# A retention and FFN block on eight cores: TensorE transposes, loads on one queue, a shorter last pipeline with its norm on GpSimd

## What was changed

- The transposes of x, of k (chunk by chunk) and of the second norm's output move from DMA to TensorE (against an identity), each with a ScalarE eviction; the first norm's scale and shift are applied in that eviction in place of VectorE. `USE` lists the order in which three PSUM banks are taken.
- All loads but the small constants go to SyncE's queue in the order of need, some with waits before them. The decay tables are made on ScalarE by `Exp` instead of being loaded.
- v of chunk c+1 is computed during the scores of chunk c, two q groups of the next block during the last chunk of blocks 1 and 2.
- Last stage: the FFN trails by up to two pairs; GpSimd makes xn and the later parts of the group norm's affine, and before that the FFN's gated weights. The output projection has 3 PSUM banks where it had 4.

```diff
+ # TensorE
+ def keys_turned(c):
+     i = bank("kt", c, 0)
+     b, ci = divmod(c, 4)
+     if ci == 0: t.wait_ge(S["v_k"], 8 * b + 8)
+     for jj in range(8):
+         mm = t.transpose(pAb[i][:, 128 * jj:128 * (jj + 1)],
+                          kT[:, 512 * jj + 128 * ci:512 * jj + 128 * (ci + 1)], ident[:])
+     mm.then_inc(S["t_A"], 1)
  for b in range(NB):
+     for r in range(2 if b >= 2 else 0, 8): group("q", b, r)
+     for r in range(8): group("k", b, r)
+     values(4 * b, 0); values(4 * b, 1)
      for ci in range(4):
          c = 4 * b + ci
+         if c < NCH - 1: keys_turned(c)
          scores(c, 0)
-         group(b, 2, 2 * ci)
+         if ci < 3: values(c + 1, 0)
+         elif b in (1, 2): group("q", b + 1, 0)
          scores(c, 1)
-         group(b, 2, 2 * ci + 1)
+         if ci < 3: values(c + 1, 1)
+         elif b in (1, 2): group("q", b + 1, 1)
          attend(c)
+         if b in (1, 2) and ci in (1, 2):
+             rows_turned(b + 1, 2 * ci - 2); rows_turned(b + 1, 2 * ci - 1)
+         if b == 0 and ci == 3:
+             for g in range(4): rows_turned(1, g)
...
+ for p in range(NP + 2):
+     if p < NP: oproj(2 * p, 0)
+     if 1 <= p <= NP: x2_turned(2 * p - 2)
+     if p < NP: oproj(2 * p, 1)
+     if p >= 2: ffn_g(p - 2)
+     if 1 <= p <= NP: x2_turned(2 * p - 1)
+     if p < NP: oproj(2 * p + 1, 0)
+     if p >= 2: ffn_out(p - 2, 0)
+     if 1 <= p <= NP: ffn_s(p - 1)
+     if p < NP: oproj(2 * p + 1, 1)
+     if p >= 2: ffn_out(p - 2, 1)
  # ScalarE
+ def kt_evac(c):
+     a.wait_ge(S["t_A"], made("kt", c, 0))
+     if c >= 2: a.wait_ge(S["t_U"], c - 1)
+     a.copy(ktm[c % 2][:], pAb[USE["kt", c, 0] % 3]).then_inc(S["a_kt"], 1)
+ def ht_evac(c):                      # last stage
...
+     a.copy(dst, pT.rearrange("p (d t) -> p d t", d=8)).then_inc(S["a_ht"], 1)
  # SyncE, in order
+ x_load 0..3; m_load 0..15; w_load 0..23      # m: modulation slices, 5 buffers
+ x_load 4..7 (after weight pieces 19..22); m_load 16..20
+ x_load 8..11; m_load 21..29; x_load 12..15; m_load 30..39
+ grow, gabc; m_load 40..47; x again 0..3; winf, woutf, gbbc; wo 0..7
+ last stage: x again, stores
  # GpSimd, after the block loop's v_cb
+ winb[dc] = winf[dc] * cb1[dc]                # x8
+ wo[jj] = wot[jj % 2] * gabc                  # x8, 128x1024
+ woutg = woutf * gbbc; dg[j] = id2 * W2[j]    # 1 and x8
+ y_affine(1, jj)                              # x8, 128x512
+ for c in range(NCH):
+     g.wait_ge(S["v_rho"], 4 + c + 1)
+     if c >= 4: g.wait_ge(S["t_T"], c - 3)
+     g.tensor_scalar(xn[c % 4][:], x2[c % 8], rho[:, c:c + 1], nb[:, c:c + 1], ALU.mult, ALU.add)
+     if c < 8:
+         for jj in range(2 * (c % 4), 2 * (c % 4) + 2): y_affine(2 + c // 4, jj)
```

More of the change, by code:

```diff
@@ L84, in build_nc @@
     kT = A("kT", [128, 4096], BF16)
-    ktm = A("ktm", [128, 4096], BF16)
+    ktm = [A(f"ktm{i}", [128, D], BF16) for i in range(2)]
     vtm = [A(f"vtm{i}", [128, D], BF16) for i in range(2)]
@@ L269, in _ @@
                 x_stats(c, 1)
+            gemv()
+            x_rho(0)
+            for _ in range(7):
                 gemv()
@@ L272, in _ @@
             v.tensor_scalar_add(ca1[:], modc[:, 8:16], 1.0).then_inc(S["v_ca"], 1)
-            x_rho(0)
             for _ in range(8):
                 gemv()
[L276 to L281, removed]
+            v.wait_ge(S["a_tab"], 16)
             v.wait_ge(S["d_cst"], 16)
+            v.wait_ge(S["d_mask"], 16)
             for b in range(NB):
@@ L291, in _ @@
                     k_evac(b, jj)
[L292 to L297, removed]
+                    if b in (1, 2):
+                        x_stats(4 * (b + 1) + jj // 2, jj % 2)
+                if b in (1, 2):
+                    x_rho(b + 1)
                 if b == 2:
@@ L304, in _ @@
                     s_evac(c, 0)
-                    if b < 3 and ci == 3:
-                        for dc in range(4, 8):
-                            h_affine(b + 1, dc)
+                    if b >= 1 and ci < 3:
+                        for jj in range(3 * ci, min(3 * ci + 2, 8)):
+                            y_stats(jj, b - 1)
                     s_evac(c, 1)
[L309 to L313, removed]
+                    if b >= 1 and ci < 2:
+                        y_stats(3 * ci + 2, b - 1)
+                    if b == 0 and ci in (1, 2):
+                        for i in range(4 * ci, 4 * ci + 4):
+                            x_stats(4 + (i - 4) // 2, i % 2)
+                    if b == 0 and ci == 2:
+                        x_rho(1)
+                    if b == 0 and ci == 3:
+                        for _ in range(4):
                             gemv()
-                    if b < 3 and ci == 2:
-                        for dc in range(4):
-                            h_affine(b + 1, dc)
+                    if b in (1, 2) and ci >= 2:
+                        for _ in range(ci):
+                            gemv()
                     if b == 3 and ci == 0:
@@ L321, in _ @@
                         v.tensor_scalar_add(cb1[:], modc[:, 32:40], 1.0).then_inc(S["v_cb"], 1)
[L322 to L337, removed]
                 if b == 3:
@@ new lines, in _ @@
+            for c in range(4):
+                x_load(c)
+            for i in range(16):
+                m_load(i)
+            for i in range(24):
+                w_load(i)
+            for c in range(4, 8):
+                s.wait_ge(S[f"d_w{c - 1}"], 48)
+                x_load(c)
+            for i in range(16, 21):
+                m_load(i)
+            for c in range(8, 12):
+                x_load(c)
+            for i in range(21, 30):
+                m_load(i)
+            for c in range(12, 16):
+                x_load(c)
@@ new lines, in _ @@
+            for i in range(30, 40):
+                m_load(i)
+            s.wait_ge(S["v_g"], 8)
+            for i in range(2):
+                with nc.allow_non_contiguous_dma(reason="1024 numbers"):
+                    s.dma_start(grow_d[i:i + 1, :].rearrange("o (j p) -> (o p) j", p=128),
+                                gav[i][:]).then_inc(S["d_row"], 16)
+            s.wait_ge(S["d_row"], 32)
+            s.dma_start(gabc[:], grow_d[0:1, :].to_broadcast((128, D))
+                        ).then_inc(S["d_gabc"], 16)
@@ new lines, in _ @@
+            for i in range(40, 48):
+                m_load(i)
+            for c in range(4):
+                s.wait_ge(S["a_xn"], 13 + c)
+                s.dma_start(xt[c][:], x_d[128 * c:128 * (c + 1), :]).then_inc(S[f"d_x{c}"], 16)
+            s.wait_ge(S["v_mod"], 48)
+            s.dma_start(winf[:], win_d[:, :]).then_inc(S["d_win"], 16)
+            s.dma_start(woutf[0:65, :], woutb_d[:, :]).then_inc(S["d_wout"], 16)
+            s.dma_start(gbbc[0:65, :], grow_d[1:2, :].to_broadcast((65, D))
+                        ).then_inc(S["d_gbbc"], 16)
@@ new lines, in store @@
+            def store(c):
+                s.wait_ge(S["v_fin"], 2 * c + 2)
+                s.dma_start(out_d[128 * c:128 * (c + 1), :], x2[c % 8]
+                            ).then_inc(S[f"d_o{c % 8}"], 16)
+            for p in range(NP + 2):
+                if 2 * p + 4 < NCH:
+                    x_again(2 * p + 4)
+                if p >= 2:
+                    store(2 * p - 4)
+                if 2 * p + 5 < NCH:
+                    x_again(2 * p + 5)
+                if p >= 2:
+                    store(2 * p - 3)
@@ L509, in _, with bank @@
         def _(t):
-            def group(b, kind, r):
-                n = 24 * b + 8 * kind + r
+            last = {n: use for use, n in USE.items()}
+            nuse = [0]
+            def bank(*use):
+                n = nuse[0]
+                assert USE[use] == n
+                nuse[0] += 1
                 if n >= 3:
-                    sem, val = evacuated(n - 3)
+                    sem, val = evacuated(last[n - 3])
                     t.wait_ge(sem, val)
+                return n % 3
@@ L532, in group, with values @@
-                mm.then_inc(S["t_qkv"], 1)
+                    if kind == "q" and r == 0:
+                        t.wait_ge(S["a_h"], 8 * b + dc + 1)
+                    mm = t.matmul(pA[i][:], w[:, 1024 * r + 128 * dc:1024 * r + 128 * (dc + 1)],
+                                  hT[b % 2][:, 512 * dc:512 * (dc + 1)],
+                                  start=(dc == 0), stop=(dc == 7))
+                mm.then_inc(S["t_A"], 1)
+            def values(c, hf):
+                i = bank("v", c, hf)
+                b, ci = divmod(c, 4)
+                if c == 0:
+                    t.wait_ge(S["a_w"], 20 + 4 * hf)
+                for dc in range(8):
+                    mm = t.matmul(pA[i][:],
+                                  hT[b % 2][:, 512 * dc + 128 * ci:512 * dc + 128 * (ci + 1)],
+                                  wv[:, 4096 * hf + 512 * dc:4096 * hf + 512 * (dc + 1)],
+                                  start=(dc == 0), stop=(dc == 7))
+                mm.then_inc(S["t_A"], 1)
```

(187 more changed lines are left out.)

417 lines of the change are left out of this document (170 added, 247 removed).

## The computation

```python
mod = (silu(c) @ wmod).reshape(8, 6, 1, 1024)
sa, ca, ga, sb, cb, gb = mod[:, 0], ..., mod[:, 5]
ga, gb = [(2 * (g >= 0) - 1) * max(abs(g), 0.25) for g in (ga, gb)]
h = layernorm(x) * (1 + ca) + sa
q, k, v = h @ W_q.T, h @ W_k.T, h @ W_v.T            # 16 heads of 64
attn = (q k^T) * gamma_h ** (t - s) [t >= s] / 8     # no softmax
y = groupnorm(attn @ v)                              # per head, over 64 features and 2048 tokens
x = x + ga * (y @ W_o.T)
h = layernorm(x) * (1 + cb) + sb
s = h @ Win + bin                                    # 64 numbers per token
g = sum_h relu(s * W1 + b1) * W2 + b2                # 16 inner units for each of the 64
x = x + gb * (g @ Wout + bout)
```

## Where the time went without the edit

| | us |
|---|---|
| median of three runs | 492.38 (492.12 to 496.77) |
| profiled execution | 496.3, span of its slowest core 494.5 |
| spans of the eight cores | 473.1 to 494.5 |
| busy in the span: TensorE / VectorE / ScalarE / GpSimd | 318.1 / 287.0 / 146.5 / 60.5 |
| last cast of W_v ends, in the chain | 106.6 |
| last masked scores written | 347.4 |
| output projection starts | 361.4 |
| last VectorE instruction of the chain | 490.8 |
| granted TensorE clock, mean of the slowest core | 0.871 |

### One profiled run, no edit

How to read it: one execution, slowest core, us unless ns; L and a number is a source line. 1 busy time by engine, 2 the same in 40 slices (tenths; PEclk the granted TensorE clock), 3 DMA queues, 4 the chain that set the end, 5 groups by cost and what they waited for, 6 DMA issues and landing times.

```text
span 494.5 us, 6728 instructions; the slowest of 8 cores (473.1 to 494.5 us)
## 1 busy us (share of the span) xinstructions
PE 318.1 (64%) x2194; PEld 150.9 (31%) x2194; DVE 287.0 (58%) x559; ACT 146.5 (30%) x223; POOL 60.5 (12%) x90
## 2 busy tenths in 40 slices
PE   0000249508069998959961979988476959768563
PEld 0000113203035444524430434444332424334231
DVE  1468218129038688657870649877858575657432
ACT  1004243255114132410310330024102455525542
POOL 4000030004000001200000001557301000000000
PEclk9999987958669999979995889999768898889855
DMA  8999999999982128940299675594406486643433
GB/s 207 326 324 270 239 314 339 316 288 226 308 138 86 44 43 107 276 152 22 44 33 113 77 186 148 167 222 124 172 3 173 126 209 171 206 135 111 134 131 136
DMA packets 72237, 84.63 MB, mean 171 GB/s; under 512 B 54970, under 2 KB 54986, under 8 KB 71948
## 3 DMA queue, kind: packets, MB, share of 16 engines
q1 hardware_dynamic: 61420, 44.07, 38.4%
q0 software_dynamic: 10784, 40.13, 27.7%
HBM read 63.21 MB, written 8.40 MB: 145 GB/s over the span
## 4 chain that ended last, share of the span: by engine, by line
PE 42%; DMA 28%; DVE 13%; issue 8%; ACT 5%; SPq 3%; DVEq 0%; ACTq 0%
PE pA L523 17%; PE pA L528 9%; DMA ktm<-kT 8%; PE pA L629 7%; DMA mst<-wm 6%; DMA ybf<-wv 5%; DMA ybf<-wk 4%; DMA hT<-xn 3%; SPq L451 3%; DVE ybf L373 2%; DVE scr L183 2%; PE pS L546 2%; PE pS L641 2%; DMA ybf<-wq 2%; PE pY L572 1%
## 5 line engine op out<-in xcount | busy, mean ns | idle before, releaser
L523 PE MATMUL pA<-hT,wq_sb 128*128 128x512 bf16 x256 | 60.9, 401 | 65.6 <-ACT wq_sb L710 58.6
L183 DVE SCALAR_TENSOR_TENSOR scr<-mst,sil 128x1024 bf16<-128x1024 f32 x48 | 58.5, 1219 | 22.4 <-DMA mst<-wm 20.7
L238 DVE TENSOR_TENSOR stl<-pS,mask 128x512 bf16<-128x512 f32 x64 | 41.2, 685 | 51.9 <-PE pS L546 51.5
L523 PE MATMUL pA<-hT,wk_sb 128*128 128x512 bf16 x256 | 57.9, 387 | 17.4 <-DVE kT L227 17.4
L528 PE MATMUL pA<-wv_sb,hT 128*128 128x512 bf16 x256 | 67.3, 410 | 0.0
L629 PE MATMUL pA<-wq_sb,ybf 128*128 128x512 bf16 x192 | 53.9, 437 | 17.7 <-DVE ybf L373 11.7
L523 PEld LDWEIGHTS pA<-hT,wq_sb 128*128 128x128 bf16 x256 | 25.9, 102 | 98.8 <-issue 72.5
L732 ACT CAST vtm<-pA 128x512 bf16<-128x512 f32 x32 | 18.8, 586 | 106.7 <-PE pA L528 106.7
L791 POOL DMA_DIRECT2D mst<-wm x32 | 16.9, 528 | 217.8 <-DVE scr L183 217.8
L523 PEld LDWEIGHTS pA<-hT,wk_sb 128*128 128x128 bf16 x256 | 25.4, 99 | 49.2 <-issue 20.3
L217 DVE SCALAR_TENSOR_TENSOR qT<-pA,csts,qtab 128x512 bf16<-128x512 f32 x32 | 23.9, 748 | 22.8 <-PE pA L523 22.4
(11 more groups left out here) (86 smaller groups left out, 361.2 us busy)
## 6 DMA issues: line engine op xcount, KB each, us to landing
xt<-x POOLq DMA_DIRECT2D x32, 512.0 KB, 7.3
mst<-wm POOLq DMA_DIRECT2D x32, 512.0 KB, 10.2
mst<-wm SPq DMA_DIRECT2D x16, 512.0 KB, 12.4
ybf<-wq SPq DMA_DIRECT2D x8, 512.0 KB, 10.1
ybf<-wk SPq DMA_DIRECT2D x8, 512.0 KB, 20.2
ybf<-wv SPq DMA_DIRECT2D x8, 512.0 KB, 21.4
qtab<-wo POOLq DMA_DIRECT2D x8, 512.0 KB, 4.5
out<-wk_sb SPq DMA_DIRECT2D x8, 512.0 KB, 2.9
```

The source lines that it names most:

```text
L183: v.scalar_tensor_tensor(scr[:], mst[i % NM][:], 1.0, sil[:], ALU.mult, ALU.mult, accum_out=modc[:, k:k + 1]).then_inc(S["v_mod"], 1)
L238: v.tensor_mul(stl[c % 2][:, o:o + 512], pS[gg][:], mask[:]).then_inc(S["v_S"], 1)
L523: mm = t.matmul(pA[n % 3][:], w[:, 1024 * r + 128 * dc:1024 * r + 128 * (dc + 1)], hb_[:, 512 * dc:512 * (dc + 1)], start=(dc == 0), stop= ...
```

## Timing with the edit

Faster: a run takes 11.2% less time than it did.

The kernel takes 438.24 us (median of four runs) where the kernel before takes 494.57 us in the same set of runs: ratio 0.888, 95% interval 0.881 to 0.894. The prediction was 402 us with a range of 378 to 436 us: the direction was right, and the time lies 2 us above the range and 36 us above the estimate. One run of each kernel (472.08 us after, 502.29 us before) fell into a slower state of the chip and is left out of the ratio.

The account below looks back on a forecast made before the run. Loading, DMA transposes and the last stage's TensorE waits were taken as bounds. Loading and blocks to 265 us, group norm 13 to 15 and last stage 111 gave 390 us; 3% for stalls made 402 us, range 378 to 436.

Parts of the forecast that it names:

- reserve of 3%: Whole kernel: stalls the forecast could not see add 3% to 390 us, giving 402 us.
- Loading done at 79 us, 23 MB at 315 to 325 GB/s.: Load stage: 44 loads of 512 KB take about 73 us, so values start near 79 us instead of 106, about 27 gained.
- Four blocks of 512 tokens in 186 us (30, 55, 52, 49).: Blocks 0 to 3: from 79 us they end near 109, 164, 216 and 265 us, against 346.7 before.
- 2 to 4 us a block: Each block: time added for the transposes on TensorE and their ScalarE evictions.
- the 23 us for a block's chunks: Each block: its chunk phase costs about 23 us, taken from block 3's undisturbed one.
- 27.75: Each block: its projections cost 27.75 us, read from the profile before.
- about 5 us that the sum had for them: First block: 5 us added for its late hT.
- The chain stands 20.35, 16.83 and 19.12 us on transposes.: Chain of the kernel before: these waits on DMA transposes were the second of three kinds of bounding wait.
- Group norm 13 to 15 us.: Group norm, between the blocks and the last stage: keeps 13 to 15 us.
- Last stage 111 us, with the first xn 8 us late behind GpSimd's other work.: Last stage: 88 us plus 8 for the late first xn and a drain of 14 to 16, 111 us against 129.
- 88 plus 8: Last stage: 88 us at about 11 us of TensorE per pair, plus about 8 us for the late first xn.
- The way to a slower kernel, GpSimd passes of 5 us each.: Last stage: passes of 5 us, not 2.35, bind every pair; with loading no faster, 507 us; chance of slower 0.03.

## Review

### Why the prediction was right about the direction and 36 us too low

The kernel became 11% faster because three stages each lost about 20 us. Loading: fewer bytes stand ahead of the last weight. The trace before moved 31.5 MB up to 106 us at 297 GB/s, the trace after 24.9 MB up to 87 us at 286 GB/s; the rate did not rise. Putting 2.1 MB ahead of the modulation slices moved the last weight back by 6 to 7.5 us. Blocks: the waits on DMA transposes are gone; the old kernel with plain copies in their place lost 24 us, from 491.5 to 467.65 us, and between its profiled execution and that of the kernel before the four blocks lost 27 us. The change itself shows this gain in the first block, 17.0 us; in the second and third other work and another wait took its place. Last stage: about half of its 20.5 us is what the second norm costs in ScalarE's queue: with the norm put back there, and GpSimd otherwise paced as in the change, the stage takes 122.2 us instead of 112.6. What the shorter pipeline and the transposes on TensorE give of the other half was not separated; plain copies in place of the transposes made the old last stage no shorter (136.6 us, 133.1 before).

Term by term, the prediction summed to 390 us before its reserve of 3%, and the slowest core of the profiled execution after took 436.0 us:

- *Loading done at 79 us, 23 MB at 315 to 325 GB/s.* Measured 88.0 us. The step took the rate of the good slices for the whole stage. It missed 1.8 MB (broadcasts, small constants, first later loads), the slow first slice, and a hole of about 4 us that the change makes itself: the Exp passes for the decay tables stand ahead of the first norm's square root on ScalarE, and the reductions that free the load buffers wait 5.14 us behind it. With the Exp passes moved behind the norm the last weight landed 3.7 us earlier.
- *Four blocks of 512 tokens in 186 us (30, 55, 52, 49).* Measured 220.1 us (37.5, 61.7, 71.9, 49.0). This is the step that failed: 34 of the 46 us. It added up work per block, with parts of that work too small, and let nothing new bind. The largest single part is a wait: the two gates are stored as 2048 packets of 4 bytes, the store takes 19.3 us to land, and VectorE waited 10.9 us in block 2. Stored as 128 rows of 32 bytes per gate, the store took 1.9 us, block 2 fell from 71.9 to 62.1 us, and the kernel took 429.5 us. The kernel before has the same store, where the waits on transposes may have covered it. Block 1 has no such wait: TensorE was busy for 58.6 of its 61.7 us at a granted clock of 1.00. There the sum missed two groups of 8 matmuls of the next block's q projection that the change moves in (3.7 us); block 3, which gives two away, took the 49 us of the sum. The transposes cost TensorE 6.6, 4.6, 5.2 and 1.9 us in the four blocks, where 2 to 4 us a block stood for them and their evictions. And the 23 us for a block's chunks were read from the last block, up to its last masked scores: in the old kernel with plain copies for transposes, block 1 took 53.9 us, not 27.75 plus 23; and the 52 us for block 2 lie under even these two plus 2. An estimate from these, 53.9 + 4.6 + 3.7 = 62.2 us, comes near the 61.7 measured. In block 0, at a granted clock of 0.80, ScalarE's four norm passes hold up the eviction of k, for which TensorE stood 1.6 us; the eight evictions of hT before the next block took 5.5 us, about the 5 us that the sum had for them.
- *The chain stands 20.35, 16.83 and 19.12 us on transposes.* The chain charges a wait in full, however much other work ends inside it, and it is the chain of one core: the third wait is in the chain of two of the eight. With copies in place of all transposes, blocks 0, 1 and 2 lost 15.0, 7.1 and 8.5 us, 31 us together and not 56.
- *Group norm 13 to 15 us.* Measured 15.3 us: GpSimd's prepared weights run beside it, and three VectorE instructions on 128 x 8 numbers took 1.25, 1.42 and 2.19 us where such ones take 0.17.
- *Last stage 111 us, with the first xn 8 us late behind GpSimd's other work.* Measured 112.6 us, but made up otherwise. The sum ran to VectorE's last instruction, which began 108.9 us after the first output projection; the 3.7 us behind it stood in no term. The first xn started 0.2 us after its factors were ready, since a GpSimd pass costs 0.77 us (affine) or 1.20 us (xn) and not the 2.35 us of the two-input product; a pair takes 11.85 us, not 11, the last output projection ended 89.7 us after the first began (88 plus 8 in the sum), and the 19.2 us from there to VectorE's last instruction are longer than the 14 to 16 of the sum.
- *The way to a slower kernel, GpSimd passes of 5 us each.* It did not happen, by the same two durations.

### What to carry to other kernels

A wait in the chain is worth what the stage loses when that wait alone is taken away, and a cheap way to learn it is a kernel that does the same moves without the slow form (copies for transposes). Look at the chains of several cores before a wait is priced. When long waits go, look for what can bind next: here a store of 4-byte pieces. And a queue's order counts on every engine: a pass that only prepares something for later must not stand ahead of the one that frees the load buffers.

### What the runs showed of the hardware

A store of 2 x 1024 single numbers (4 KB each) took 19.3 us to land, and behind it VectorE stood 5.8 to 11.2 us on seven of the eight cores, in a wait for which the profile names no owner; as rows of 32 bytes it landed in 1.9 us, and no such wait is left on any core. How the store holds the engines up is open: the first 16 KB instruction packet behind it took 0.9 to 9.7 us by core (0.9 to 1.25 us with the rows), but some waits ended before that packet had landed, and the long waits are not those of the slow packets. The Trainium skill, "Runtime: NRT & Kernel Launch", section "Instruction fetch mechanics", calls the cost of crossing from one instruction block to the next mostly hidden. The kernel with the packed store agrees, with packets of 0.9 to 1.25 us and no wait behind them; whether the waits beside the 4-byte store are such fetches, no run here shows.

GpSimd's work can hold up a small VectorE instruction. In the kernel after, ahead of the first output projection (timeline):

```profile
318.70 1.42 DVE L371 TENSOR_TENSOR ga_a<-gsd,pack_sb 128x8 f32<-128x8 f32 x1
320.06 2.33 POOL L974 TENSOR_TENSOR sil<-mst 65x1024 bf16<-65x1024 f32 x1
320.23 2.19 DVE L373 TENSOR_TENSOR gtmp<-gms,ga_a 128x8 f32<-128x8 f32 x1
322.38 3.62 POOL L977 TENSOR_SCALAR sil<-csts,pack_sb 128x64 bf16<-128x64 f32 x8
322.53 0.18 DVE L375 TENSOR_TENSOR ga_b<-pack_sb,gtmp 128x8 f32<-128x8 f32 x1
```

The 2.19 us instruction ends as the GpSimd product of 2.33 us does, and the same kind of instruction takes 0.17 to 0.18 us where nothing holds it up. The Trainium skill, "SBUF — State Buffer", section "Who interferes with whom", says that a VectorE instruction with two inputs in SBUF and a GpSimd instruction that reads SBUF shut each other out for a whole instruction. The row of 2.19 us agrees. The last row does not show it: 0.18 us, though by the profile, whose times of GpSimd are rough, a GpSimd pass had begun just before. And with GpSimd passes of 0.75 us back to back, one VectorE instruction took 5.92 us on three cores, about eight passes, and at most 1.02 us on the other five, so the wait need not end with the first pass.

TensorE's granted clock in the last stage rose from 0.81 to 0.91 of full speed, and where TensorE had waited some us (7.8 us in one case), the next eight matmuls of 512 columns took 3.3 to 3.6 us instead of 1.8 to 1.9, about the step between its levels of 1.2 and 2.4 GHz.
